# The second normalisation on ScalarE, as factor times value plus offset

### What is the reference?

```python
def layernorm(x):                       # over the 128 features
    return (x - mean(x)) / sqrt(var(x) + 1e-5)

x = x + gnn(layernorm(x), adj)          # graph block: projections, adj @ f, gate, elu
n = layernorm(x)                        # the second normalisation
shared = gelu(n @ W1s + b1s) @ W2s + b2s
rw     = softmax(n @ Wr)                # 8 experts, the two best are kept
routed = sum over the two of weight * (gelu(n @ W1p[e] + b1p[e]) @ W2p[e] + b2p[e])
x = x + shared + routed
```

### What was edited?

ScalarE now makes the normalised values in four activations, each as factor times value plus offset, with `rs2` as the factor and minus mean times `rs2` as the offset. VectorE makes the offsets of all four tiles in one operation on 128x4 numbers, and its four operations on 128x128 are gone. The activations wait for the offset and for the `low` of the batch before, and `high` waits for the activations.

```diff
+        off2 = sb("off2", [P, 2, T])
...
             def high(half, par):
                 b, turn, p = back(half, par, 3)
-                act.wait_ge(xn2_done, b + 1)
+                act.wait_ge(off2_made, b + 1)
+                if not (known(b) and b < 1):
+                    act.wait_ge(low_done, b)
+                for t in range(T):
+                    last = act.activation(xn2[:, t], x2[:, p, t], ACT.Identity, bias=off2[:, p, t:t + 1], scale=rs2[:, p, t:t + 1])
+                last.then_inc(xn2_done, 1)
                 if not (known(b) and b < 2):
                     act.wait_ge(scattered[p], 16 * 2 * T * turn)
                     act.wait_ge(xc_turned, b - 1)
                     act.activation(xr_meta[:, p, :, 0], xr_meta[:, p, :, 0], ACT.Copy, bias=float(4 * S))
                 elif b == 0:
                     act.wait_ge(const_made, 4)
+                act.wait_ge(xn2_done, b + 1)
                 act.activation(xr[:, p, :, 0:D], xn2[:], ACT.Copy).then_inc(high_done, 1)
...
-            def normalise2_tile(half, par, t):
+            def second_offset(half, par):
                 b, turn, p = back(half, par, 3)
-                if t == 0:
-                    dve.wait_ge(rsq2, b + 1)
-                    if not (known(b) and b < 1):
-                        dve.wait_ge(high_done, b)
-                last = dve.tensor_scalar(xn2[:, t], x2[:, p, t], mv2[:, p, t, 0:1], rs2[:, p, t:t + 1], ALU.subtract, ALU.mult)
-                if t == T - 1:
-                    last.then_inc(xn2_done, 1)
+                dve.wait_ge(rsq2, b + 1)
+                dve.scalar_tensor_tensor(out=off2[:, p], in0=mv2[:, p, :, 0], scalar=-1.0, in1=rs2[:, p], op0=ALU.mult, op1=ALU.mult).then_inc(off2_made, 1)
...
                 if s3:
-                    normalise2_tile(half, par, 0)
-                    normalise2_tile(half, par, 1)
+                    second_offset(half, par)
                 if s4:
                     dve.wait_ge(route, r + 21)
                     dve.tensor_tensor(w[:, T:2 * T], w[:, 0:T], r_exp[:], ALU.mult).then_inc(route, 1)
-                if s3:
-                    normalise2_tile(half, par, 2)
-                    normalise2_tile(half, par, 3)
```

More of the change, by code:

```diff
@@ L185, in build @@
             sem("xc_turned"), sem("xc_out"), sem("logits_done"), sem("gap_exp"), sem("rank_done"), sem("route"), sem("rows_go"))
+        off2_made = sem("off2_made")
         counted, count_done, pad_rows, tables = sem("counted"), sem("count_done"), sem("pad_rows"), sem("tables")
```

### What does the profiler show before the change?

How to read it: one execution, slowest core, us unless ns; L and a number is a source line. 1 busy time by engine, 2 the same in 40 slices (tenths; PEclk the granted TensorE clock), 3 DMA queues, 4 the chain that set the end, 5 groups by cost and what they waited for, 6 DMA issues and landing times.

```text
span 595.8 us, 17903 instructions
## 1 busy us (share of the span) xinstructions
PE 500.6 (84%) x4818; PEld 391.6 (66%) x4819; DVE 502.1 (84%) x1539; ACT 396.9 (67%) x938; POOL 340.0 (57%) x338
## 2 busy tenths in 40 slices
PE   1778889888888887466789999999999999888883
PEld 1556656566655655325578888888888888556662
DVE  1588888898888988868379999999999999579997
ACT  2777666777777665466366666666667676677771
POOL 5222777787878887767026666666666677700000
PEclk9998889999999999767999999999999999999998
DMA  8474666555555554623323233233323222089922
GB/s 263 156 222 148 186 185 180 181 195 181 181 181 199 195 181 137 185 94 112 98 70 89 84 89 88 84 89 87 85 84 89 89 74 68 12 295 271 291 63 72
DMA packets 86228, 83.87 MB, mean 141 GB/s; under 512 B 8412, under 2 KB 66418, under 8 KB 86194
## 3 DMA queue, kind: packets, MB, share of 16 engines
q1 hardware_dynamic: 77266, 65.78, 36.5%
q0 software_dynamic: 8928, 17.67, 8.9%
HBM read 52.73 MB, written 27.41 MB: 135 GB/s over the span
## 4 chain that ended last, share of the span: by engine, by line
PE 44%; DVE 18%; issue 12%; POOL 11%; ACT 8%; DMA 3%; SPq 1%; ACTq 1%; DVEq 0%; POOLq 0%
PE ps L1285 9%; POOL expert_rows L436 7%; PE ps L1269 6%; PE ps L1288 5%; PE ps L1271 5%; PE ps L1270 5%; PE ps L1121 5%; DVE x_all L999 3%; PE ps L1258 2%; DVE h_lo L885 2%; ACT h_hi L540 2%; DVE work L653 2%; ACT adj_sb L539 1%; DVE work L643 1%; POOL expert_out L457 1%
## 5 line engine op out<-in xcount | busy, mean ns | idle before, releaser
L457 POOL DMA_INDIRECT expert_out<-y_sb,dest x142 | 149.1, 1050 | 89.3 <-issue 60.3
L436 POOL DMA_INDIRECT expert_rows<-xr,idx x128 | 137.9, 1077 | 53.7 <-issue 35.4
L604 ACT ACTIVATE adj_sb<-ps,b 128x256 f32<-128x256 f32 x284 | 111.2, 474 | 65.4 <-PE ps L1271 59.2
L1285 PE MATMUL ps<-w,h_hi 128*128 x568 | 97.4, 273 | 1.9 <-DVE h_lo L1021 1.2
L1021 DVE TENSOR_TENSOR h_lo<-adj_sb,h_hi 128x1024 f16<-128x1024 f32 x71 | 87.5, 1233 | 2.4
L1269 PE MATMUL ps<-xb,w 128*128 128x256 f16 x284 | 77.7, 274 | 3.5 <-issue 1.1
L1288 PE MATMUL ps<-w,h_lo 128*128 x568 | 78.0, 219 | 0.0
L1270 PE MATMUL ps<-xb,w 128*128 128x256 f16 x284 | 77.4, 273 | 0.0
L1271 PE MATMUL ps<-xb,w 128*128 128x256 f16 x284 | 77.4, 273 | 0.0
L1148 PE MATMUL ps<-work 128*128 128x128 f32 x512 | 63.3, 283 | 1.7 <-issue 1.4
L1148 PEld LDWEIGHTS ps<-work 128*128 128x128 f32 x512 | 60.3, 196 | 2.8 <-issue 2.6
(11 more groups left out here) (165 smaller groups left out, 1174.6 us busy)
## 6 DMA issues: line engine op xcount, KB each, us to landing
adj_sb<-in_adj_dram SPq DMA_DIRECT2D x16, 1024.0 KB
rows_sb<-expert_rows SPq DMA_DIRECT2D x71, 130.0 KB
work<-in_x_dram SPq DMA_DIRECT2D x32, 256.0 KB
work<-expert_out SPq DMA_DIRECT2D x16, 512.0 KB, 5.0
x_all<-work SPq DMA_DIRECT2D x16, 256.0 KB, 3.5
xn_t<-xc SPq DMA_DIRECT2D x16, 256.0 KB
xcb<-xn_t SPq DMA_DIRECT2D x16, 256.0 KB, 3.3
out_dram<-x_all SPq DMA_DIRECT2D x16, 256.0 KB, 2.2
```

The lines of the kernel that those rows point to most:

```text
L436: pool.indirect_dma_start(rows, bass.IndirectOffsetOnAxis(ap=idx[:, p, j:j + 1], axis=0), xr[:, p, j % T].bitcast(I32), None).then_inc(sca ...
L457: pool.indirect_dma_start(ytok, bass.IndirectOffsetOnAxis(ap=dest[:, 2 * k + h:2 * k + h + 1], axis=0), y_sb[:, k % SAVES, h], None, bound ...
L604: last = act.activation(h_sb[:, q, c, 0:BLK], ps[:, 2 * q + c // 2, (c % 2) * BLK:(c % 2 + 1) * BLK], ACT.Gelu, bias=b1[:, bass.ds(e * FC ...
L1285: pe.matmul(ps[:, 4 + q, 2 * s * D:2 * (s + 1) * D], h_hi[:, q, c, s * P:(s + 1) * P], w, start=(c == 0 and s == 0), stop=False)
```

### How long did it take before?

| | us |
|---|---|
| measured, median of 3 runs (lowest to highest) | 599.91 (599.55 to 600.52) |
| profiled execution, its own time | 597.87 |
| span of its trace | 595.8 |
| TensorE (PE) busy | 500.6 (84%) |
| VectorE (DVE) busy | 502.1 (84%) |
| ScalarE (ACT) busy | 396.9 (67%) |
| GpSimd (POOL) busy | 340.0 (57%) |

### What was expected?

A ring of handovers sets the pace; its stretch from rs2 to the low half goes from 2.26 to 0.17 + 0.19 + 1.00 + 0.86 = 2.22 us, -0.6 to +1.6 us over 16 batches: 600.2 us, range 597.8 to 603.5 us.

### Did it help?

The kernel now needs 1.1% more time.

The changed kernel takes 607.59 us (median of 4 runs, 606.80 to 608.48) against 600.14 us: 7.45 us more, ratio 1.0114 with a 95% interval of 1.0086 to 1.0141. It is slower by about 1%, and the time lies above the range that was given.

What follows compares the result with a forecast made beforehand.

Steps and rivals of the forecast that it cites:

- the range that was given: Time of the whole changed kernel: 597.8 to 603.5 us, around a forecast of 600.2 us.
- the round of handovers: Around the change, a ring of small handovers between engines was said to set the pace, not one engine's load.
- the price of an activation: ScalarE's four activations, one every 0.25 us as line 498 follows line 496: 1.00 us until the next instruction starts.
- the sum: Stretch from rs2 to the low half in the changed kernel: 0.17 + 0.19 + 1.00 + 0.86 = 2.22 us against 2.26 us.
- The offset and the handover to ScalarE: Start of the stretch: 0.17 us for VectorE's offset operation on 128x4, then 0.19 us for the handover, as before.
- The way from the small operation ahead of the high half to the low half: End of the stretch: small operation, high half and handover back stay as they are, 0.86 us; up to 0.1 us more allowed.
- the stretch begin when GpSimd's reciprocal root ends: The stretch that counts was taken from the end of GpSimd's root rs2 to VectorE's low half, 2.26 us before.
- strongest slower case: ScalarE's four activations don't overlap: 0.36 us each, 1.44 us instead of 1.00, 0.4 us in each of 16 batches, 606.3 us.
- A slower kernel: Outcome for the whole kernel: chance 0.30 for slower, beside 0.50 for the same and 0.20 for faster.
- VectorE's freed time became waiting: On VectorE, the freed microsecond was to become waiting ahead of the low half, next in its program.

### Why was the prediction wrong?

**The main cause.** The four activations stand on the round of handovers that sets the step, and they take longer there than VectorE's four operations did. From the start of VectorE's part (its first operation of the second normalisation before, the offset after) to the start of its remainder, the low half, it was 2.19 to 2.26 us before and 2.61 to 2.69 us after, and the steps grew by as much, from 13.71 and 14.05 us to 14.10 and 14.50 us. Taking the offset operand away, all else kept, brought this stretch to 2.27 to 2.32 us and the time to 1.0018 (0.9978 to 1.0057) of the kernel before. Leaving both operands out brought 1.90 to 1.95 us and 0.9987 (0.9958 to 1.0016).

**The step that failed: the price of an activation.** The prediction let the four activations follow each other every 0.25 us, 1.00 us in all. That spacing was read from an activation with one operand for each partition, followed by one with none, and the new ones have two. They took 0.479 us each, 0.39 us apart (1.65 us for four, less 0.479, over three), and the next instruction started after 1.55 us, 0.55 us later than in the sum. Even four with one operand stood 0.30 us apart. The three forms on the same 128x128 tile measured 0.293 us with no such operand, 0.387 us with one and 0.479 us with two: 0.092 to 0.094 us for each operand. The Trainium skill, page ScalarE: Activation LUTs, section What ACT_TABLE_LOAD costs, states 186 ns plus 0.833 ns for each element of a partition, and about 93 ns more for each pointer operand, which for 128 elements is an estimate of 293, 386 and 479 ns; the traces agree to 1 ns.

**Smaller terms.** The offset and the handover to ScalarE were put at 0.36 us and took 0.17 us in one kind of step and 0.27 us in the other, which hid part of the error. The way from the small operation ahead of the high half to the low half was put at 0.86 us and took 0.89 and 0.85 us. The prediction let the stretch begin when GpSimd's reciprocal root ends, which was so in the step that it read (0.04 us before VectorE went on). In the changed kernel the root ends 0.62 us before the offset starts, and GpSimd's scatters, 24.1% of the chain between 100 and 215 us before, are not among its leading lines: by the chain it is now a round through TensorE, VectorE and ScalarE, without GpSimd, that sets the step.

**The slower way that was named.** The prediction's strongest slower case, four activations that don't overlap, 1.44 us and 606.3 us, was near what happened, by luck: they do overlap, by 0.09 us, but each is longer than the row that was read. A slower kernel was given a chance of 0.30 in all.

**What was right.** VectorE's freed time became waiting, as forecast: its wait ahead of the low half went from 0.27 to 1.43 us. With four operations of the old size put back on a spare tile the stretch stayed 2.61 us and VectorE still waited 0.59 us. And ScalarE's load in itself doesn't matter at this size: in the kernel before, two added copies, 0.92 us in each step, ahead of ScalarE's wait for the normalised values left the time at 0.9998 (0.9956 to 1.0041), while one copy of 0.52 us behind that wait lengthened the time from the first of the first stage's 16 low halves to the last from 213.5 to 217.0 us. In the changed kernel there is less room for such work: ScalarE stood idle for 1.19 us ahead of its part in the kernel before, and stands idle for 0.28 us or not at all ahead of the activations.

**How much the stretch explains.** The trace of the changed kernel with VectorE's operations put back had the same stretch, and late in the stage its clock fell only behind the last projection, as in the kernel before. From the first low half to the last it lies 4.7 us above the kernel before (218.2 less 213.5), and the stage's first stretch was 0.76 us longer (2.69 against 1.93): by this estimate the stretch costs about 5.4 us. That execution took 605.98 us at a mean granted clock of 0.969, and two of the kernel before with one added copy behind ScalarE's wait, at the same clock and with a stretch longer by 0.3 us, took 604.56 and 605.65 us, so 4.0 to 5.4 us above the 600.58 us of the kernel before. All this is less than 16 times 0.4 us, since not every step grew: early in the stage the low halves lay 14.72 us apart before and 14.82 us after, and 14.75 us before and 14.10 us after.

**What stays open.** The measured loss was 7.45 us, and 10.3 us in a second comparison (611.34 against 601.03 us). Part of the rest is TensorE's clock, which fell from 2.4 to 1.2 GHz one step earlier than in the kernel before, ahead of the last projection instead of behind it, in both traces of the changed kernel. That cost about 3 us in one (four pairs of matmuls at some 1.65 us instead of 0.9) and about 0.6 us in the other (a late step of 14.83 instead of 14.19 us). All eight measured executions of the changed kernel have a mean granted clock of 0.955 to 0.961, against 0.963 to 0.974 in 28 of 32 of the kernel before, so the lower clock goes with the change. Just before the fall TensorE had stood idle for 2.46 us waiting for the low half, against 1.93 us before; but it stood idle for the same 2.46 us with VectorE's operations put back, and there the clock stayed at 1.00 through that projection. Whether the longer stretch brings the early fall about, and how much of the 2 to 5 us beyond the stretch is the clock's, isn't shown.

### What carries over to other kernels?

Price an activation by its operands for each partition and not by a neighbour that has other ones: here two of them turned 0.293 us into 0.479 us, four times in a row. Before moving work from a busy engine to an idler one, ask where the work will stand on the round of handovers: here 0.92 us on ScalarE was free ahead of its wait, and 0.4 us behind it was paid in nearly every step. VectorE was busy 84% of the span and still got nothing from being relieved, since it waits next in its program for ScalarE's result.

### What did the runs show of the hardware?

Consecutive activations on 128x128 overlap by about 0.09 us, with operands for each partition or without: 0.39, 0.30 and 0.21 us from one to the next with two, one and none (1.65, 1.28 and 0.91 us for four), where one alone takes 0.479, 0.387 and 0.293 us. An activation that waits for an earlier one on its own engine started 0.03 us after that one's end (163.37 to 163.40) and 0.13 us after the start of the small one between them; without such a wait it was 0.12 us before. So that wait cost next to nothing.

The granted clock can fall after TensorE has resumed: in the changed kernel it stood idle for 2.46 us until 236.78, worked at 1.00 until 238, had a mean of 0.53 from 238 to 240, and was at 0.50 from there to 250.
